# Runs of constant products on TensorE in eight of its waits, and two table loads of ScalarE moved behind three copies

**Profiler page.** How to read it: one execution, slowest core, us unless ns; L and a number is a source line. 1 busy time by engine, 2 the same in 40 slices (tenths; PEclk the granted TensorE clock), 3 DMA queues, 4 the chain that set the end, 5 groups by cost and what they waited for, 6 DMA issues and landing times.

```text
span 803.3 us, 16716 instructions
## 1 busy us (share of the span) xinstructions
PE 707.5 (88%) x5182; PEld 568.7 (71%) x5183; DVE 472.0 (59%) x1213; ACT 374.7 (47%) x881; POOL 355.7 (44%) x310
## 2 busy tenths in 40 slices
PE   3988960899999999997988999589999999999991
PEld 2757950466666666665877988478888888888871
DVE  4898798643433333335789897946544545554540
ACT  5797557333333333333455764724344344344430
POOL 3429980123222322220666874034555556555331
PEclk9997995899999999997999999789999999999996
DMA  9970044041211121115312234512232333232335
GB/s 267 413 290 1 1 142 148 27 114 27 37 27 26 28 38 26 26 20 158 100 53 79 81 99 141 182 41 41 47 46 47 53 53 49 44 47 45 40 35 149
DMA packets 37177, 66.02 MB, mean 82 GB/s; under 512 B 3776, under 2 KB 29360, under 8 KB 35568
## 3 DMA queue, kind: packets, MB, share of 16 engines
q1 hardware_dynamic: 23696, 46.90, 17.6%
q0 software_dynamic: 13248, 18.21, 14.4%
q10 hardware_dynamic: 192, 0.38, 0.1%
HBM read 44.83 MB, written 23.35 MB: 85 GB/s over the span
## 4 chain that ended last, share of the span: by engine, by line
PE 70%; DVE 16%; ACT 5%; DMA 3%; issue 2%; POOL 2%; POOLq 0%; SPq 0%; DVEq 0%
PE PS L788 15%; PE PS L981 15%; PE PS L994 15%; PE PS L806 8%; PE PS L1349 3%; PE PS L796 3%; DVE tops L734 2%; PE PS L1376 1%; ACT Y L2000 1%; PE PS L966 1%; DMA Y<-in_wtok_dram 1%; DVE h L2504 1%; PE PS L2151 1%; POOL X L1598 1%; PE PS L1357 1%
## 5 line engine op out<-in xcount | busy, mean ns | idle before, releaser
L788 PE MATMUL PS<-X,Y 128*128 x576 | 133.7, 382 | 1.1 <-DVE Y L886 1.1
L1160 POOL DMA_INDIRECT sum<-X,dest x45 | 88.5, 1967 | 96.9 <-ACT X L1063 81.4
L994 PE MATMUL PS<-X 128*128 x720 | 125.7, 273 | 1.9 <-ACT X L1063 1.9
L981 PE MATMUL PS<-X 128*128 128x256 f16 (+1 forms) x768 | 122.6, 265 | 0.7 <-issue 0.7
L1053 ACT ACTIVATE X<-PS,X 128x256 f32<-128x256 f32 (+1 forms) x192 | 72.8, 463 | 103.3 <-PE PS L981 100.2
L952 POOL DMA_INDIRECT sum<-Y,dest x24 | 38.1, 1586 | 148.3 <-ACT Y L863 148.3
L897 DVE SCALAR_TENSOR_TENSOR Y<-PS,Y 128x512 f32<-128x512 f32 x48 | 36.1, 751 | 111.4 <-PE PS L788 111.2
L981 PE MATMUL PS<-X,Y 128*128 128x256 f16 (+1 forms) x384 | 100.1, 264 | 0.0
L788 PEld LDWEIGHTS PS<-X,Y 128*128 128x128 f16 x576 | 56.8, 99 | 60.3 <-issue 3.5
L994 PE MATMUL PS<-Y,X 128*128 x360 | 98.2, 273 | 0.0
L981 PEld LDWEIGHTS PS<-X 128*128 x768 | 71.8, 97 | 10.7 <-issue 1.3
(11 more groups left out here) (398 smaller groups left out, 1410.2 us busy)
## 6 DMA issues: line engine op xcount, KB each, us to landing
X<-in_w_dram SPq DMA_DIRECT2D x11, 1024.0 KB, 16.6
stage<-in_w_dram SPq DMA_DIRECT2D x16, 512.0 KB, 3.6
sum<-h SPq DMA_DIRECT2D x2, 2048.0 KB, 7.6
xs<-Y SPq DMA_DIRECT2D x2, 1040.0 KB, 5.6
xs<-Y SPq DMA_DIRECT2D x2, 1032.0 KB, 6.0
h<-in_txt_dram SPq DMA_DIRECT2D x2, 1024.0 KB, 17.2
Y<-in_patches_dram SPq DMA_DIRECT2D x3, 672.0 KB, 8.2
sum<-h SPq DMA_DIRECT2D x2, 768.0 KB, 6.3
```

Source lines behind the costliest of these rows:

```text
L788: ins = nc.tensor.matmul(PS[:, 2 * u + s, 0:F0], x_[:, slot, k, :], w_[:, at_:at_ + F0], start=(n == 0), stop=(n == 3 * KC - 1))
L981: ins = nc.tensor.matmul(PS[:, 2 * s + c // 2, (c % 2) * T1:(c % 2) * T1 + tokens], part[:, off:off + P], x_[:, slot, k, 0:tokens], start= ...
L994: ins = nc.tensor.matmul(PS[:, 4 + a, 0:D], h_[:, s, c, a * P:(a + 1) * P], part[:, off:off + D], start=(s == 0 and c == 0 and n == 0), st ...
L1160: nc.gpsimd.indirect_dma_start(out=sum1, out_offset=bass.IndirectOffsetOnAxis(ap=dest[:, i:i + 1], axis=0), in_=y1buf[:, u % 2, i - first_ ...
```

**Timings so far.**

| what | value |
|---|---|
| time, median of 3 runs | 805.38 us (804.9 to 805.58) |
| span of the profiled execution | 803.3 us |
| TensorE busy | 707.5 us, 88% of the span |
| VectorE busy | 472.0 us, 59% |
| ScalarE busy | 374.7 us, 47% |
| GpSimd busy | 355.7 us, 44% |
| TensorE on the chain that ended last | 70% of the span |
| VectorE on that chain | 16% |

**Task.**

```python
h = tokens_of_patches(x)                      # layernorm, [768 x 256] product, layernorm, positions, class token
h = concatenate([h, txt], axis=1)             # 16 x 165 x 256, float32
h = h + scan_attention(layernorm(h))          # in-projection, selective scan, gelu gate, out-projection
h = h + experts0(layernorm(h))                # 4 groups (top 1) x 2 experts, width 512, silu(gate) * up
h = h + softmax_attention(layernorm(h))       # causal, one head of 256, rotary positions
h = h + experts1(layernorm(h))                # 4 experts (top 2), width 1024, gelu
```

**Modification.** A function `keep_clock(n, bank)` issues n products of a constant 128 x 128 tile of bfloat16 ones with itself, into the first 128 columns of a bank of PSUM. Nothing reads these results. TensorE's program calls it in nine places, which make eight waits or stretches between operations: 55 products at the very start, once the ones and the first patches are there; 60 behind the routing products of layer 0; 32 and 45 around the products that map slots to rows in layer 0; 35 and 15 in the preparation of attention; 8 and 16 around the first projection of attention; and 85 ahead of the products that map slots to rows in layer 1. The call with 32 is also preceded by a wait of its own for `rows_known`. On ScalarE, the Gelu and the Exp at the start of attention, with their table loads, move behind the three copies of the transposed weights.

```diff
+        def keep_clock(n, bank):
+
+            for _ in range(n):
+                nc.tensor.matmul(PS[:, bank, 0:P], onesb[:, :], onesb[:, :], start=True, stop=True)
...
         def pe_rest(pe):
             pe_count(pe, 0)
+            pe.wait_ge(rows_known, 1)
+            keep_clock(32, 4)
             pe_slots(pe, 0, NT, SLOT0, inrow0, intile0)
+            keep_clock(45, 4)
             pe.wait_ge(w0_split, XW // CW)
...
                 ins.then_inc(prep_psum, 1)
+                keep_clock(35, 4)
                 pe.wait_ge(prep_copied, 2)
...
                 ins.then_inc(prep_psum, 1)
+                keep_clock(15, 4)
                 pe.wait_ge(prep_copied, 4)
 
             prepare_logits()
             image(0)
             text(0, 0)
+            keep_clock(8, 5)
             project(0, 0)
+            keep_clock(16, 5)
             text_values(0, 0)
...
         def act_attention(act, roots, normal):
-            act.wait_ge(small1_loaded, 16)
-            nc.scalar.activation(gb1, c_b1c, ACT.Gelu).then_inc(gb_ready, 1)
-            nc.scalar.activation(scratch, c_b1c[:, 0:2], ACT.Exp)
-
...
             nc.scalar.activation(bT.rearrange("p i k -> p (i k)"), PS[:, 5, 0:2 * KC], ACT.Copy).then_inc(prep_copied, 1)
+            act.wait_ge(small1_loaded, 16)
+            nc.scalar.activation(gb1, c_b1c, ACT.Gelu).then_inc(gb_ready, 1)
+            nc.scalar.activation(scratch, c_b1c[:, 0:2], ACT.Exp)
             act.wait_ge(prep_psum, 4)
...
             biases_rest()
+            keep_clock(85, 3)
             pe_slots(pe, 1, TOPK * NT, SLOT1, inrow1, intile1)
...
+            pe.wait_ge(consts_ready, 1)
+            pe.wait_ge(patches_loaded[0], 16)
+            keep_clock(55, 7)
             pe.wait_ge(consts_loaded, 16)
             pe.wait_ge(wt_loaded, 16)
...
             prepare_routes()
+            keep_clock(60, 7)
             pe.wait_ge(base_ready, 1)
             o_matmul(0)
```

**Outcome.** The kernel needs nearly the same time, 0.45% less.

The changed kernel takes 801.59 us, the kernel before 804.6 us, each the median of 20 runs. The ratio is 0.9955, with a 95% interval of 0.9941 to 0.9968. That is 0.45% faster, or about 3.6 us (804.6 x 0.0045). The forecast was 796 us with a range of 790 to 802, and a gain of 9.3 us. Five of the changed kernel's 20 executions took 811.1 to 813.4 us, while none of the kernel before took more than 807.7; the ratios leave such executions out, so they need not equal the quotient of the medians, and with them the mean of all 20 is 803.6 us against 804.4.

The account below looks back on a forecast made before the run. TensorE was taken to bound the expert stages, where the change adds nothing; gains come between stages, from waits filled to keep its clock up. Five terms sum to 11.3 us, less 2 us: 9.3 us faster, 796 us, range 790 to 802.

Parts of the forecast that it names:

- The start: Kernel start: with the clock up beforehand, twelve products save 2.7 us, the transposes about half a microsecond; taken as 3 us.
- The scan stage: Behind the 3.54 us wait, out-projection, scan sums and gate products shrink some 5 us; GpSimd's splits and VectorE leave 2.5 us.
- Layer 0's map: Layer 0's slot map: the transfer of rows and a maximum on VectorE set the end, so only 0.3 us.
- The start of attention: First projection (4.05 us against 2.50) and preparation ahead speed up; VectorE's other work bounds the gain to about 4 us.
- Layer 1's map: Layer 1's slot map took 5.22 us, half at full clock; operands come from VectorE in three pieces, so 1.5 us.
- the 2 us of deduction: Taken off the sum for product runs ending behind the event they wait for, and for shifted waits in attention: 2 us.

**Why the forecast was wrong.**

The forecast summed five terms to 11.3 us, took 2 off for overruns and shifted waits, and came to 9.3 us faster. Measured were 3.6 us (ratio 0.9955, 0.9941 to 0.9968). The direction was right, the size was not.

- **The main cause.** Nearly all of the gain comes from the start of attention, and the other five runs of products, forecast at 7.3 us, brought nothing that can be measured. With only the four runs of products there (35, 15, 8, 16) and ScalarE's move of its table loads, the kernel was at 0.9956 (0.994 to 0.9971) of the kernel before, which is 3.5 us, as much as the whole change. With only the other five runs it was at 0.9993 (0.9976 to 1.0011), 0.6 us and at most 1.9. The forecast had 4 us for the first part, which was right.
- **The start, forecast 3 us: the step that failed first.** It was taken for granted that a run of products leaves the clock up. The 55 products ended at 12.2 us; the weights that TensorE waits for landed at 14.4. After 2.21 us of idling TensorE ran at half clock again and twelve products took 4.86 us, where 2.7 had been reckoned. The text projection began only 0.23 us earlier. Of what is missing, 1.7 us is a landing that came later than in the profile of before (14.42 against 12.74 us); in the profiles of this case it came anywhere between. Counted from the landing, that stage took 28.5 us in the kernel before and 27.8 and 28.3 in two kernels without the 55 products; with them it took 24.7, 26.6, 26.6 and 27.9. The 24.7 is from the kernel with only the five runs outside attention: there the wait was 1.83 us, the clock held, and the lead was 3.5 us. So the size was reckoned well for the case in which the clock holds, but the case doesn't come every time.
- **The scan stage, forecast 2.5 us.** The clock did what was forecast: the out-projection took 2.04 us in place of 3.91, and VectorE ended the stage 3.5 us earlier (it did so by 3.0 us in one execution without these products too, where the clock rose earlier). But then its operation on 22 columns took 2.86 us in place of 0.18, until GpSimd's last subtraction was over, and the lead was 0.83 us. The step that failed is that what TensorE gains here reaches the next stage: in these two profiles 0.6 us did (0.83 - 0.23), where 2.5 had been reckoned. The forecast had named GpSimd's weight splits, as a brake on ScalarE's gates, and had not followed them to their end at 118.1 us. In the profile of before that chain ran from 73 us on with a longest gap of 0.55 us, and no clock of TensorE shortens it. With its last two subtractions replaced by short fills, the same operation took 0.18 us and layer 0's experts began 1.2 us earlier; the time, 0.9935 (0.9903 to 0.9966), is too uncertain to add to that. The Trainium skill has the rule, in SBUF — State Buffer, Who interferes with whom: GpSimd and VectorE share a pair of ports, and for an operation of VectorE in a two-port mode, whoever starts first keeps it for the whole instruction. By that rule, the trace agrees in the end of the hold (117.86 us, within 0.05 us of GpSimd's). But the operation was held past the end of the subtraction that ran when it came, at 115.7 us, through a second one, and no run here shows in which mode it ran.
- **Layer 0's map, forecast 0.3 us.** The lead grew from 0.83 to 1.12 us. Right.
- **The start of attention, forecast 4 us.** The lead grew from 1.30 to 4.58 us at the first scores, and the part alone measured 3.5. Right in size. The move of the table loads alone measured 0.9989 (0.9977 to 1.0002), 0.9 us; in the traces it shortened the stage from 23.4 to 22.2 us, and the whole part to 20.1. The rest, some 2 to 2.6 us by difference, comes with the runs of products, though whether the runs alone would have it wasn't run.
- **Layer 1's map, forecast 1.5 us.** The map itself ended much earlier, but its reader, VectorE, first works through its small operations: it read the map at 521.45 us, right behind them. The lead grew by 0.44 us. The forecast looked at the operands' producer and not at the reader's own program.
- **What the 2 us of deduction stood for.** One overrun shows: the 35 products ended about 0.7 us behind the copies that they cover (365.3 to 366.0), and it cost nothing, since TensorE waited 1.08 us for ScalarE a step later. What took time back was another wait, ahead of layer 1's first gathered rows: TensorE idled there for 3.6 us in two parts, and its next work ran partly at half clock, 4.6 us in place of 3.1. With a run of 45 products in that wait it was 3.1 us again; the kernel was at 0.9933 (0.9905 to 0.996), an interval that still holds the 0.9955 of the change without it. The loss isn't caused by the 85 products ahead of the map: a kernel without them has it, and the kernel with only the five runs outside attention, these 85 among them, hasn't. Why the kernel before has none in its profile stays open: its wait was 2.47 us, that of the kernel with attention's part alone 2.57.
- **What no term stood for.** An addition of VectorE on 1536 columns took 4.58 us in the kernel before and 1.95 in the changed kernel, but 14.28 us in one execution with the further 45 products, beside 28 subtractions of GpSimd in a row. A change that shifts VectorE against GpSimd's chain can lose there more than it gains. Whether it costs the changed kernel itself time was not seen in a profile.

**What to carry to other kernels.**

Filling a wait of TensorE pays only where TensorE's next work is what the kernel waits for, so follow the lead past the place to the next reader: here an elementwise engine's own list, and a long chain on a third engine, took it. A run of fixed length in front of a transfer whose landing moves by a microsecond or two can miss either way: where it ends early, the clock may be down again when the real work comes (55 products, 2.2 us of idling behind them), and where it ends late, it holds the work back (with 90 products it began about 1 us behind the landing). Compare starts of the same instruction before and after along the whole span, in more than one execution of each; busy time and the mean clock both went up in places that brought nothing.

**What the runs showed of the hardware.**

- A run of 128-column bfloat16 products took 59 ns each at full clock (60 in 3.52 us) and 112 ns at half (32 in 3.59 us). The Trainium skill, in TensorE: Matmul & The Clock Gate, Wait — 56ns, not 53.3ns?, has 55.6 and 106.7 ns from start to start; the trace agrees, as the group's time has the last product's latency in it.
- Whether the clock is still up after a wait of about 2 us varies between executions and places: after 1.83 us idle it was full (twelve transposes in 1.34 us), after 2.21 us half (2.34 us; granted clock 0.50 from 15 us on), and after 2.44 us full once more (1.34 us; 1.00 from 14 to 15 us), though the twelve products behind them were slow again (4.50 us). In the kernel with attention's part alone, with no run of products outside attention, the clock had risen by the second out-projection at 79.02 us (1.97 us for its eight products, where the kernel before took 2.78). The text projection began at 37.74 to 42.11 us in four kernels with the 55 products and at 41.26 to 41.99 in three without a run there, so a single profile of a change in clock can mislead by 1 to 3 us.
- A VectorE operation on 128 x 22 values took 2.86 us and 3.08 us beside GpSimd's float32 subtractions, across the boundary between two of them, and 0.18 us in a gap between two short fills that stood in their place.
- A VectorE addition on 128 x 1536 values took 1.95, 4.58 and 14.28 us beside the same chain of GpSimd, in three kernels that don't differ in either.
